# A graph layer's edge stage: tiles released by twos instead of by blocks, and attribute products spread among the one-hot products

## The edit

GpSimd waits for tiles two at a time: before each pair of gathers it waits until the two tiles that lay in that place have been used, by a counter `tiles_used` that TensorE raises after every second one-hot product. VectorE's two waits on the old counter use the new one with the count of a full block. On TensorE, the four attribute products of the chunk after next no longer stand together in front of the eight one-hot products: one stands in front of every two. The wait for the PSUM half stays in front of the first, and the signal that the half is ready stays behind the last.

```diff
+RELEASE = 2
+USES = TILES_B // RELEASE
...
-                need(pool, hidden_summed, b - (SLOTS - 1))
                 pool.sem_inc(pool_turns, 1)
-                gather(table, j, TILES_LAST if isinstance(b, int) and b == LAST else TILES_B)
+                tiles = TILES_LAST if last_one(b) else TILES_B
+                for t in range(0, tiles, RELEASE):
+
+                    need(pool, tiles_used, (b - SLOTS) * USES + t // RELEASE + 1)
+                    if not isinstance(b, int) or b >= SLOTS:
+                        pool.sem_inc(pool_turns, 1)
+                    gather(table, j, range(t, min(t + RELEASE, tiles)))
...
+            def attr_step(i, j, q, two):
+                b = block_of(i, j)
+
+                if q == 0 and two == 0:
+                    attr_loaded_for(i, j)
+                if two == 0:
+                    need(pe, summed, b * PAIRS + (q - 1))
+                last = attr_product(i, j, q, two, True)
+                if two == attr_steps(b, q) - 1:
+                    last.then_inc(pre_ready, 1)
...
-            def hidden_sums(i, j, q):
+            def hidden_sums(i, j, q, nxt=None):
...
+                steps = attr_steps(block_of(*nxt[:2]), nxt[2]) if nxt else 0
                 for t in range(tiles):
+                    if t % 2 == 0 and 0 < t // 2 < steps:
+                        attr_step(*nxt, t // 2)
                     last = pe.matmul(seg[:, j % 2, q * WINDOW:(q + 1) * WINDOW], slot_rows(j)[:, q * PAIR + t, :],
                                      mask[:, j % 2, q, t, :], start=(t == 0), stop=(t == tiles - 1))
-                if q == pairs_of(b) - 1:
-                    last.then_inc(hidden_summed, 1)
+                    if t % RELEASE == RELEASE - 1 or t == tiles - 1:
+                        last.then_inc(tiles_used, 1)
...
                         if exists(*nxt) and nxt[2] < pairs_of(block_of(*nxt[:2])):
-                            attr_products(*nxt)
+                            attr_step(*nxt, 0)
+                        else:
+                            nxt = None
                         if q == 0:
                             update_sums(*behind(i, j, 2))
-                        hidden_sums(i, j, q)
+                        hidden_sums(i, j, q, nxt)
...
-                need(dve, hidden_summed, b - 1)
+                need(dve, tiles_used, (b - 1) * USES)
...
-                dve.wait_ge(hidden_summed, b + 1)
+                dve.wait_ge(tiles_used, b * USES + (-(-TILES_LAST // RELEASE) if last_one(b) else USES))
```

More of the change, by code:

```diff
@@ L217, in gnn_layer @@
         mask_sums_made = sem("mask_sums_made")
-        hidden_summed = sem("hidden_summed")
+        tiles_used = sem("tiles_used")
         part_copied = sem("part_copied")
@@ L389, in gather @@
             def gather(source, j, tiles):
-                for t in range(tiles):
+                for t in tiles:
                     pool.indirect_dma_start(slot_rows(j)[:, t, :], None, source, bass.IndirectOffsetOnAxis(index[0:EDGES, j, t:t + 1], 0))\
@@ L400, in gather_block @@
                     pool.wait_ge(index_loaded[j], i * 16)
-                need(pool, hidden_summed, b - (SLOTS - 1))
                 pool.sem_inc(pool_turns, 1)
-                gather(table, j, TILES_LAST if isinstance(b, int) and b == LAST else TILES_B)
+                tiles = TILES_LAST if last_one(b) else TILES_B
[4 more added lines that the diff above has]
+                    gather(table, j, range(t, min(t + RELEASE, tiles)))
             pool.wait_ge(index_early_loaded, 16)
             for j in range(EARLY):
-                gather(x, j, TILES_B)
+                gather(x, j, range(TILES_B))
             for k in range(UNROLL):
@@ L468, in attr_product, with attr_steps @@
                                  w_attr_sb[:, :], start=True, stop=stop)
-            def attr_products(i, j, q):
[L471 to L478, removed]
+            def attr_step(i, j, q, two):
[7 more added lines that the diff above has]
+                    last.then_inc(pre_ready, 1)
+            def attr_steps(b, q):
+                return -(-tiles_of(b, q) // 2)
+            def attr_products(i, j, q):
+                for two in range(attr_steps(block_of(i, j), q)):
+                    attr_step(i, j, q, two)
             def early_products(j, q):
@@ L552, in wide_sums @@
                     pe.matmul(spare[:, 0:WIDE], w_both[:, :], part_wide, start=False, stop=True).then_inc(wide_ready, 1)
-                if q == pairs_of(b) - 1:
-                    pe.wait_ge(wide_added, s * WINDOWS + WINDOWS)
-                    pe.sem_inc(hidden_summed, 1)
+                pe.wait_ge(wide_added, s * WINDOWS + WINDOWS)
+                pe.sem_inc(tiles_used, -(-tiles // RELEASE))
             def finish_group(g):
```

## What the kernel has to compute

```python
def reference(x, src, dst, edge_attr, msg_w1, msg_b1, msg_w2, msg_b2, upd_w1, upd_b1, upd_w2, upd_b2):
    h = jnp.maximum(_layernorm(x, axis=-1), 0.0)
    m_in = jnp.concatenate([h[src], edge_attr], axis=1)
    messages = jax.nn.relu(m_in @ msg_w1 + msg_b1) @ msg_w2 + msg_b2
    aggregated = jax.ops.segment_sum(messages, dst, num_segments=12500)
    u = jax.nn.relu(jnp.concatenate([h, aggregated], axis=1) @ upd_w1 + upd_b1)
    return x + (u @ upd_w2 + upd_b2)
```

## Where the time went without the edit

| what | value |
| --- | --- |
| time, median of three runs | 4885.09 us (4869.18 to 4887.03) |
| profiled execution: its time and its span | 4894.43 us, 4892.6 us |
| TensorE (PE) matmul busy | 2380.2 us, 49% |
| GpSimd (POOL) busy | 2962.4 us, 61% |
| VectorE (DVE) busy | 1438.8 us, 29% |
| ScalarE (ACT) busy | 537.4 us, 11% |
| chain that ended last | PE 46%, issue 45% |
| mean granted TensorE clock | 0.651 of full speed |

### Profiler output for the unedited kernel

The page is one execution under the profiler, slowest core; times in us unless marked ns, Lnnn a source line. Parts: engine busy times, 40 slices in busy tenths (PEclk is TensorE's granted clock), DMA queues, the critical chain, the costliest instruction groups (busy, mean ns, idle before and its releaser), DMA issues.

```text
span 4892.6 us, 32136 instructions
## 1 busy us (share of the span) xinstructions
PE 2380.2 (49%) x10672; PEld 1972.4 (40%) x10672; DVE 1438.8 (29%) x1593; ACT 537.4 (11%) x629; POOL 2962.4 (61%) x3133
## 2 busy tenths in 40 slices
PE   2325454454454454454544545535445445535557
PEld 1225343443343343343433433434344334434447
DVE  2413322232232222222322322223232223323336
ACT  2311000010010000000000100001000000101112
POOL 5445666666666666666566666666666665665550
PEclk6756666666666666666666666656666666666668
DMA  5312222222222222222222222222222222223221
GB/s 126 105 41 57 66 69 63 73 62 69 66 71 64 68 66 61 73 62 75 61 68 67 68 63 66 68 65 70 64 65 70 61 75 61 71 77 84 84 84 55
DMA packets 154623, 340.75 MB, mean 70 GB/s; under 512 B 73895, under 2 KB 74919, under 8 KB 154187
## 3 DMA queue, kind: packets, MB, share of 16 engines
q0 software_dynamic: 100000, 205.00, 16.7%
q1 hardware_dynamic: 46165, 121.97, 7.5%
q10 hardware_dynamic: 8406, 13.14, 0.8%
HBM read 327.06 MB, written 12.81 MB: 69 GB/s over the span
## 4 chain that ended last, share of the span: by engine, by line
PE 46%; issue 45%; another core or an unknown queue 5%; DVE 2%; ACT 1%; ACTq 0%; DMA 0%; SPq 0%; DVEq 0%
PE pre L467 21%; PE seg L513 20%; PE spare L530 2%; PE spare L529 2%; PE spare L563 1%; DVE space L999 0%; ACT h_space L684 0%; PE pre L488 0%; ACT rows L734 0%; DMA space<-firsts 0%; ACT h_space L773 0%; DVE rows L959 0%; PE pre L497 0%; DVE rows L953 0%
## 5 line engine op out<-in xcount | busy, mean ns | idle before, releaser
L391 POOL DMA_INDIRECT rows<-table,index x1517 | 1439.4, 949 | 963.2 <-issue 536.4
L391 POOL DMA_INDIRECT x_all<-table,index x1536 | 1453.7, 946 | 826.0 <-issue 599.1
L467 PE MATMUL pre<-w_attr_sb,attrs 128*128 128x256 f32 x3126 | 1102.7, 482 | 558.0 <-issue 505.0
L467 PEld LDWEIGHTS pre<-w_attr_sb,attrs 128*128 128x128 f32 x3126 | 718.9, 242 | 783.1 <-issue 647.7
L513 PE MATMUL seg<-space,rows 128*128 128x80 f32 x3178 | 545.3, 306 | 738.2 <-issue 732.4
L513 PE MATMUL seg<-space,x_all 128*128 128x80 f32 x3072 | 519.1, 302 | 745.0 <-issue 744.5
L513 PEld LDWEIGHTS seg<-space,rows 128*128 128x128 f32 x3178 | 533.8, 233 | 770.4 <-issue 752.1
L513 PEld LDWEIGHTS seg<-space,x_all 128*128 128x128 f32 x3072 | 504.7, 228 | 793.6 <-issue 781.6
L959 DVE TENSOR_TENSOR x_all<-pre,x_all 128x1024 f32<-128x1024 f32 x192 | 234.1, 1222 | 1346.9 <-remote 1185.9
L959 DVE TENSOR_TENSOR rows<-pre,rows 128x1024 f32<-128x1024 f32 (+1 forms) x190 | 230.7, 1219 | 1267.3 <-remote 1101.0
L1013 DVE TENSOR_REDUCE h_space<-space 128x240 f32<-128x1920 f32 x130 | 440.2, 3387 | 0.0
(11 more groups left out here) (80 smaller groups left out, 612.4 us busy)
## 6 DMA issues: line engine op xcount, KB each, us to landing
attrs<-in_attr SPq DMA_DIRECT2D x130, 768.0 KB
x_all<-table,index POOLq DMA_INDIRECT x1536
rows<-table,index POOLq DMA_INDIRECT x1517
table<-rows SPq DMA_DIRECT2D x25, 224.0 KB
h_space<-in_x ACTq DMA_DIRECT2D x13, 224.0 KB
out<-h_space ACTq DMA_DIRECT2D x13, 224.0 KB
x_all<-in_x ACTq DMA_DIRECT2D x12, 224.0 KB
out<-x_all ACTq DMA_DIRECT2D x12, 224.0 KB
```

The lines of the kernel that those rows point to most:

```text
L391: pool.indirect_dma_start(slot_rows(j)[:, t, :], None, source, bass.IndirectOffsetOnAxis(index[0:EDGES, j, t:t + 1], 0))\
L467: return pe.matmul(columns(j, q, PAIR)[:, two * 2 * D:(two + 1) * 2 * D], attrs[:, j % 2, start:start + EDGES], w_attr_sb[:, :], start=Tru ...
```

## On the chip

The edit cost 2.1% of the run time.

The changed kernel takes 4981.76 us (median of four runs, 4946.38 to 5012.31), the kernel before 4882.38 us over the runs made beside it: a ratio of 1.0206, 95% interval 1.0133 to 1.0278. It is slower, by 1.3 to 2.8%; 1.7% faster was forecast.

A forecast was written before the change was run, and what follows sets the result against it. The prediction took GpSimd's gathers and TensorE, which hold each other in the edge stage, as the bound. Shorter long waits save 144 us, extra pauses give back 60, net 85: 4800 us, range 4640 to 4930.

The forecast's parts named there:

- the gathers starve TensorE: Edge stage: while gathers run TensorE does one matmul in 2 us; about 2 us after GpSimd pauses, 18 in 2 us.
- only the length of GpSimd's pauses can be saved: Edge stage: TensorE needs about one GpSimd pause per 1.1 to 1.3 blocks, so pauses can only be shortened, not removed.
- release by twos shortens the long waits: GpSimd's 18 waits of about 15 us for one-hot products end at about 7 us: 144 us saved, 60 given back.
- the change leaves the index load alone: GpSimd's waits of some 5 us look like the index load and stay; shortened long waits end where it lands, about 7 us.
- the later attribute sums are mostly hidden: TensorE's interleaved order delays the attribute sums by about 1.5 us a chunk in fast stretches, mostly hidden.
- The other side that the prediction named: First released pair restarts gathers before TensorE recovers, so its slow mode lasts longer: about 5050 us; chance of slower 0.22.

## Looking back

### Why the prediction was wrong

The prediction was 4800 us, 1.7% faster, and the kernel takes 4981.76 us, 2.1% slower (ratio 1.0206, 1.0133 to 1.0278). The main cause is a wait that the kernel before did not have: GpSimd waits for the index list of the next block. From 500 us on, 45 of the changed kernel's 170 pauses, 392 of 838 us, end within 1.5 us behind the landing of such a list; of the 107 pauses of the kernel before none does. With the lists loaded two blocks sooner and all else of the change kept, no pause ends that way, and the time is 4797.49 us (0.9864 of the kernel before). Some 52 us of this gain come from a shorter start of the edge stage, before block 12. Behind it the earlier lists give back 136 of the 181 us by which the changed kernel is slower than the release by twos alone; what costs the other 45 us stays open.

**That the gathers starve TensorE, and that only the length of GpSimd's pauses can be saved: right.** With one gather in eight left, TensorE ran 668 matmul records in 100 us at full clock, and the kernel took 2040.56 us. With the release by twos alone the pauses did not become fewer (137 after 107) but shorter (634 us in all after 731).

**That release by twos shortens the long waits, for a net gain of 85 us: right for that half of the change, the size in part by luck.** Alone it took 4796.86 us (0.9809), 88 us less than the 4885.27 us measured beside it; GpSimd's idle time in front of the gathers fell from 1789.2 to 1683.1 us. But the forecast cut 18 waits of about 15 us to about 7 us, 144 us saved, and gave 60 us back for more pauses. Measured from 500 us on, the pauses of over 8 us went from 29 (353 us) to 3 (51 us) and the shorter ones from 78 (378 us) to 134 (583 us): 302 us saved and 205 given back. Nor was the index load the floor there: 101 of these pauses last 4 to 5 us, and 99 lie in the middle of a block, where no new list is needed.

**That the change leaves the index load alone: the step that failed.** The prediction let the shortened waits end where that load lands, as if its time were fixed. SyncE asks for the list of a block when VectorE has added up the block eight before, and the change moves both ends of the margin between this request and the first gather. Before, a gather also needed the last one-hot product of that old block, long behind the sums: a list was asked for 30.0 us (median) ahead of its first gather. Release by twos lets the gather start with the first two tiles of the old block, and 10.9 us are left. The interleaved order puts the last attribute product of a chunk behind six one-hot products, so that its sum comes later. By itself that left 27.6 us; both together leave 5.0 us, which is no margin at all: a list takes about 4 us to land (4.1 us in one case) and GpSimd another 0.97 us to start. In one pause GpSimd stopped at 2437.90, the sum came at 2440.71, the request at 2442.73, the list at 2446.81 and the gather at 2447.78. The profile's label for this wait was TensorE, whose signal came close to it by chance. The other way round, the waits of some 5 us before, which the prediction took for the index load, were none: 105 of the 107 pauses of the kernel before ended just behind the signal of a block's last one-hot product (0.8 us in the median), and none with a list.

**That the later attribute sums are mostly hidden: wrong for the same reason.** By themselves they are: the interleaved order alone even gained (4860.14 us, 0.9946). What they also release is the index load, and there the delay is exposed once the release is by twos. The two halves gain 1.9% and 0.5% apart and lose 2.1% together.

**The other side that the prediction named, restarts that cut TensorE's quiet time short: it happens, and is not the main cause.** The changed kernel has 46 pauses, 136 us, that are followed by another within four gathers. With the lists loaded earlier there are 56, 134 us, at 4797.49 us. They may have a part in the 45 us that stay open.

A rival is left out by a control: the kernel before with the earlier lists takes 4882.5 us (0.9992, 0.9974 to 1.0009), so the earlier load gains nothing where no gather waits for a list. The release by twos alone with earlier lists was not run; 8 of its pauses, 78 us, end with a list, so it might gain too. One run is not so clear: with release by eights the changed kernel took 4817.78 us, with fewer pauses that end with a list (16, 175 us) and no pause that is soon followed by another, so either would account for it.

### What to carry to other kernels

When buffers are released in smaller pieces, list every other wait that the freed engine has and measure the margin of each in the trace, here the time from a request to its first use; the wait that was 30 us early is the next bound. Before an order is changed, look up everything that the moved signal releases, two engines down the line too. When two edits are made at once and the sum is not what either gives, run each alone: here both gained.

### What the hardware showed that was not expected

While gathers run, TensorE's signals to other engines come late, not only its matmuls. Times from the kernel before, the gather's end from the timeline, the signal from the trace's semaphore times:

| event | us |
| --- | --- |
| last one-hot product of a block ends, by its record | 2390.32 |
| last gather before the pause ends | 2409.59 |
| the signal of that product arrives | 2413.88 |
| first gather of the next block | 2414.67 |

So here a product's record ends 23.6 us before anyone hears of it, and the signal comes 4.3 us after the gathers stop. The waits of some 5 us that looked like index loads were waits for these signals, as the lists had been asked for 15.5 us and more ahead. The Trainium skill, page "Perfetto Trace Analysis", section "Tensor Engine Instruction (MATMUL, LD_WEIGHTS)", says that the end of a matmul in a profile is an estimate, and that its semaphore update goes out only after the write is acknowledged. By that, a late signal behind a record that has ended is possible, and this trace agrees with 23.6 us.

When gathers start again, TensorE stays fast for some 10 us: after the gather at 2414.67 it starts 65 matmul records between 2416 and 2426 us, at a granted clock of 0.94 to 1.00 from 2418 us on. Late in the run of gathers before that pause, from 2396 to 2412 us, it starts one to three in 2 us, at a granted clock of 0.50, and the starts lie multiples of about 0.70 us apart (2403.24, 2404.64, 2406.73, 2408.15). When the gathers stop, the late signals come in a burst: with the release by twos alone, seven of them within 0.4 us (2522.56 to 2522.95). This looks like a queue of finished work that drains slowly beside gathers, but what holds it up is not settled: no run here tried other kinds of transfers.
